# One core: the last feed-forward batch by token tiles, with its output formed in one product and one sum on VectorE

## The chip, the core and the metric

The kernel runs on one core of a Trainium2 chip. The metric is the time of one execution on the device, in microseconds; three runs of the kernel before gave 917.11 to 918.25, with a median of 917.55. The engines are TensorE (PE; PEld are its weight loads), VectorE (DVE), ScalarE (ACT), GpSimd (POOL) and SyncE (SP, which only issues transfers here).

## What is computed

The layer takes x of 16 batches x 256 tokens x 256 features, in float32. An attention block comes first; the change touches nothing of it. The feed-forward block is, cut to what matters:

```
mod = (silu(c) @ wmod).reshape(16, 6, 1, 256)       # per batch: sa, ca, ga, sb, cb, gb
h = layernorm(x) * (1 + cb) + sb                    # x: with the attention's output already added
weights = sigmoid(h @ router_weight + router_bias)  # all tokens are selected (K = 256 = S)
processed = gelu(h @ w1 + b1) @ w2 + b2             # 256 -> 1024 -> 256
x = x + gb * (h + processed * weights)
```

So the output of a token is x + gb·(h + w·(product + b2)), where w is the token's router weight and gb the batch's gate row (both b2 and gb are rows along the features). It can also be written as product·(w·gb) + [w·gb·b2 + gb·h + x].

## The kernel before

A batch is two token tiles (t = 0, 1; NT = 2) of 128 tokens, which lie on the 128 partitions. All of x stays in SBUF (x_sb). Each engine has a program of its own, written by hand in order, and engines meet at semaphores (`wait_ge`, `then_inc`). The time falls into a preparation, the attention, and from about 723 us the feed-forward over 16 batches b = 0 to 15 (B = 16), the middle ones in loops and the first and last written out.

A product in float32 accuracy is made of three matmuls (`three`), over values that are split into a rounded part and a remainder (act_hi and act_lo, w2_hi and w2_lo). For one batch:

- `up`: TensorE makes the first product, 1024 hidden features x 256 tokens, into banks 0 to 3, one bank for each group g of two blocks of hidden features (`up_part`).
- `gelus` on ScalarE: per block, the rounded activation act_hi and the full one act_full; two blocks are a group (semaphore f_act).
- `split_act` on VectorE: act_lo = act_full − act_hi, 512 columns a group (f_lo). `products` runs the four splits of a batch, and puts other work for later batches between them where there are such.
- `down` on TensorE: the second product, into bank 4 (tile 0) and bank 5 (tile 1). Groups are the outer loop, then the two blocks f, then the two tiles: 4 x 2 x 2 x 3 = 48 matmuls of 128x128 by 256. Its end raises f_down.
- `mix` on VectorE: f_sum = bank + b2 (per tile), rout_w = 0.5·(tanh + 1), which is the router weight, and f_mix = f_sum·rout_w + h2 (per tile); raises f_mixed.
- `finish` on GpSimd: f_gate = f_mix·gb (per tile; the row gb is in mod_g), f_out = f_gate + x (512 columns); raises f_done.
- `store` on SP: one transfer of both tiles, 256 KB, for a batch. At its end SP waits for all stores.

VectorE and GpSimd handle batch b−1 (`mix`, `finish`) while TensorE does `up(b)` and `down(b)`. For the last batch nothing follows: `mix(B - 1, 1)` and `finish(B - 1, 1, B // 2 - 1)` stand at the ends of the two programs. b2 and the gate row are loaded long before. The tiles h2, mod_g and f_out have two slots, for even and odd batches; the last batch has slot 1. In the trace, digits of names are left out (h for h2, w_lo for w2_lo, b_row for b2_row); wq_hl holds the rounded part of w2 here, and every matmul of `three` shows as lines 442 to 444.

Of the kernel before, what the change touches and what calls it, by code (L numbers as in the profile page):

```python
# [29 lines left out]
ALU = mybir.AluOpType  # L30

P = 128
B, S, D = 16, 256, 256
NH, QL, KL, DR, DN, DV = 16, 192, 64, 64, 128, 128
DFF = 1024
NT = S // P
# [6 lines left out]
NF = DFF // P  # L43
# [10 lines left out]
def adaln_layer(nc, x, wq_a, q_norm_w, wq_b, wkv_a, kv_norm_w, wkv_b, wo, router_w, router_b,  # L54
# [3 lines left out]
    with ExitStack() as ctx:  # L58
        def sb(name, shape, dt=F32, own=ctx):
            return own.enter_context(nc.sbuf_tensor(name, shape, dt))  # L60

        def sem(name):
            return ctx.enter_context(nc.semaphore(name))
# [3 lines left out]
        bank = [banks[:, i, :] for i in range(8)]  # L67


        x_sb = sb("x_sb", [P, B * NT * D])  # L70
# [13 lines left out]
        b2_row = sb("b2_row", [P, D])  # L84
# [4 lines left out]
        act_hi = sb("act_hi", [P, NF * S], F32R, t_ctx)  # L89
        act_lo = sb("act_lo", [P, NF * S], F32R, t_ctx)  # L90
        w2_lo = sb("w2_lo", [P, NF * D], F32R, t_ctx)
# [24 lines left out]
        mod_g = sb("mod_g", [P, 2, D])  # L116
        h2 = sb("h2", [P, 2, NT * D])
# [75 lines left out]
        w1_hi, w1_lo, w2_hi = wq_hi0, wq_lo0, wq_hl1  # L193
        rout_junk = sb("rout_junk", [P, NT, D])
        rout = sb("rout", [P, 2, NT])
        rout_t = sb("rout_t", [P, 2, NT])
        rout_w = sb("rout_w", [P, 2, NT])
        f_sum = sb("f_sum", [P, NT * D])
        f_mix = sb("f_mix", [P, NT * D])
        f_gate = sb("f_gate", [P, NT * D])  # L200
        f_out = sb("f_out", [P, 2, NT * D])

# [76 lines left out]
        ld_modg = [sem("ld_modg_even"), sem("ld_modg_odd")]  # L281
# [9 lines left out]
        f_tanh = sem("f_tanh")  # L291
        f_summed = sem("f_summed")
# [5 lines left out]
        f_lo = sem("f_lo")  # L298
        f_down = sem("f_down")
        f_mixed = sem("f_mixed")  # L300
        f_gated = sem("f_gated")
        f_done = sem("f_done")
        stored = [sem("stored_even"), sem("stored_odd")]
# [37 lines left out]
        def _(sp):  # L341
            sp.dma_start(ident[:, :], ident_in).then_inc(ld_ident, 16)
            x_rows = x.rearrange("b (t p) d -> p (b t) d", p=P)
            out_rows = out.rearrange("b (t p) d -> p (b t) d", p=P)
# [21 lines left out]
            for place, head in enumerate((1, 0)):  # L366
                for n, (half, g) in enumerate(RUNS):
                    row, d = place * DR + n * 16, DN + half * 32 + g * 16
# [38 lines left out]
            def next_h(b, slot):  # L407
                sp.wait_ge(f_h2, b + 1)
                load_h(b + 2, slot)

            def next_g(b, slot):
                sp.wait_ge(f_gated, b + 1)
                load_g(b + 2, slot)
# [10 lines left out]
                    next_g(2 * i + slot, slot)  # L424
                    store(2 * i + slot, slot)
            next_h(B - 3, 1)
            for b in range(B - 4, B):
                if b < B - 2:
                    next_g(b, b % 2)
                store(b, b % 2)  # L430
            for slot in range(2):
                sp.wait_ge(stored[slot], 16 * (B // 2))


        @block.tensor
        def _(pe):
# [16 lines left out]
            for k in range(KD):  # L453
                last = nc.tensor.transpose(bank[0][:, k * B:k * B + B], c_nat[:, k * P:k * P + P], ident[0:B, 0:B])
# [3 lines left out]
            for n in range(4):  # L458
                for k in range(KD):
                    last = mm(bank[7][:, n * B:n * B + B], wmod_nat[:, k, n * P:n * P + P], silu_t[:, k * B:k * B + B],  # L460
                              start=(k == 0), stop=(k == KD - 1))
# [287 lines left out]
            leave(pe, "tensor")  # L749


            def down(b, slot, first=False, last=False):

                if not first:
                    pe.wait_ge(f_summed, b)
                for g in range(NF // 2):
                    if first:
                        pe.wait_ge(f_w, NF // 2 + g + 1)
                    pe.wait_ge(f_lo, (NF // 2) * b + g + 1)
                    for f in (2 * g, 2 * g + 1):  # L760
                        for t in range(NT):
                            a = slice(f * S + t * P, f * S + t * P + P)
                            done = three(bank[4 + t][:, 0:D], (act_hi[:, a], act_lo[:, a]),
                                         (w2_hi[:, f * D:f * D + D], w2_lo[:, f * D:f * D + D]), f == 0, f == NF - 1)
                    if g == 1 and not last:
                        turn_h(b + 1, 1 - slot)
                done.then_inc(f_down, 1)

            def up(b):
                pe.wait_ge(f_hsplit, b + 1)  # L770
                for g in range(NF // 2):
                    pe.wait_ge(f_act, (b - 1) * (NF // 2) + g + 1)
                    up_part(b, g)

            down(0, 0, first=True)
            with pe.Fori(0, (B - 2) // 2) as i:
                for slot in range(2):
                    up(2 * i + 1 + slot)
                    down(2 * i + 1 + slot, 1 - slot)
            up(B - 1)  # L780
            down(B - 1, 1, last=True)


        @block.vector
        def _(dve):
            v = nc.vector
# [350 lines left out]
            def mix(b, slot):  # L1137

                dve.wait_ge(f_down, b + 1)
                if not isinstance(b, int) or b >= 1:  # L1140
                    dve.wait_ge(f_gated, b)
                for t in range(NT):
                    v.tensor_tensor(f_sum[:, t * D:t * D + D], bank[4 + t][:, 0:D], b2_row[:, :], ALU.add)
                dve.wait_ge(f_tanh, b + 1)
                last = v.tensor_scalar(rout_w[:, slot, :], rout_t[:, slot, :], 1.0, 0.5, ALU.add, ALU.mult)
                last.then_inc(f_summed, 1)
                dve.wait_ge(f_summed, b + 1)
                for t in range(NT):
                    last = v.scalar_tensor_tensor(out=f_mix[:, t * D:t * D + D], in0=f_sum[:, t * D:t * D + D],
                                                  scalar=rout_w[:, slot, t:t + 1], in1=h2[:, slot, t * D:t * D + D],  # L1150
                                                  op0=ALU.mult, op1=ALU.add)
                last.then_inc(f_mixed, 1)

            def products(b):

                split_act(b, 0)
                if not last_batches(b, 2):
                    variance(b + 2)
                split_act(b, 1)
                split_act(b, 2)  # L1160
                split_act(b, 3)
                if not last_batches(b, 1):
                    split_h(b + 1)
                if not last_batches(b, 2):
                    normed2(b + 2)
# [23 lines left out]
            feed(B - 3, 1)  # L1189
            feed(B - 2, 0)  # L1190
            feed(B - 1, 1, last=True)
            mix(B - 1, 1)


        @block.scalar
# [254 lines left out]
        def _(pool):  # L1450
            g = nc.gpsimd
# [143 lines left out]
            def finish(b, slot, before):  # L1595

                pool.wait_ge(f_mixed, b + 1)
                pool.wait_ge(ld_modg[slot], 16 * (before + 1))
                if not isinstance(before, int) or before:
                    pool.wait_ge(stored[slot], 16 * before)  # L1600
                for t in range(NT):
                    last = g.tensor_tensor(f_gate[:, t * D:t * D + D], f_mix[:, t * D:t * D + D], mod_g[:, slot, :], ALU.mult)
                last.then_inc(f_gated, 1)
                pool.wait_ge(f_gated, b + 1)
                g.tensor_tensor(f_out[:, slot, :], f_gate[:, :], x_sb[:, bass.ds(b * NT * D, NT * D)], ALU.add).then_inc(f_done, 1)
                pool.wait_ge(f_done, b + 1)
# [23 lines left out]
                two_steps(i)  # L1630
            two_steps(B // 2 - 2)
            finish(B - 2, 0, B // 2 - 1)
            finish(B - 1, 1, B // 2 - 1)


INS = ['L0_attn_hidden_states', 'L0_attn_wq_a', 'L0_attn_q_norm_w', 'L0_attn_wq_b', 'L0_attn_wkv_a', 'L0_attn_kv_norm_w',
# [33 lines left out]
```

## Time and profile before

| | |
|---|---|
| median of 3 runs | 917.55 us (917.11 to 918.25) |
| the profiled execution | 918.03 us, of which the span from the first to the last instruction 915.9 |
| TensorE matmuls busy | 877.7 us, 96% of the span |
| GpSimd, VectorE, ScalarE busy | 683.3, 632.8 and 625.4 us |
| granted TensorE clock, mean | 0.989 of full speed |

Busy shares are over the whole span; in the last microseconds they say nothing, and the timeline has to be read there. Times in the trace count from the start of the span.

### The profile page before, as it was taken

The numbers are of one execution on the slowest core, as the hardware profiler recorded it, in microseconds if no ns is written. First come the engines' busy times: TensorE is split into PE (matmuls) and PEld (weight loads), VectorE is DVE, ScalarE is ACT, GpSimd is POOL, SyncE is SP. The second block draws the span as 40 slices with busy tenths as digits, with TensorE's granted clock in tenths as the row PEclk, the third lists the DMA queues.
The fourth block names the chain that finished last, engine by engine and source line by source line (L and its number), as shares of the span: only waits on it lengthen the run. The fifth ranks groups of instructions, "written<-read, shape, count | busy, mean of one in ns | idle before, by whom it ended". The sixth has DMA issues, their size and how long they took to land.

```text
span 915.9 us, 24052 instructions
## 1 busy us (share of the span) xinstructions
PE 877.7 (96%) x6912; PEld 794.1 (87%) x6912; DVE 632.8 (69%) x2700; ACT 625.4 (68%) x2110; POOL 683.3 (75%) x885
## 2 busy tenths in 40 slices
PE   5699989999999999999999999999998999999996
PEld 4466578899989998999899989998997899999996
DVE  3747666768667676676676766766776687778873
ACT  2467668777777777777777777777776555555552
POOL 1643578888898888888988888888888366666662
PEclk9889999999999999999999999999999999999999
DMA  9800010000000000000000000000003022112111
GB/s 274 227 1 16 35 42 2 8 0 6 0 6 6 0 6 6 0 6 0 6 6 0 6 6 0 6 0 6 6 2 110 13 59 54 52 54 46 56 43 40
DMA packets 23856, 27.64 MB, mean 30 GB/s; under 512 B 2080, under 2 KB 20592, under 8 KB 23568
## 3 DMA queue, kind: packets, MB, share of 16 engines
q1 hardware_dynamic: 23264, 27.08, 10.5%
q0 software_dynamic: 32, 0.03, 0.1%
q8 instruction: 14, 0.23, 0.1%
q10 hardware_dynamic: 528, 0.15, 0.1%
q14 instruction: 18, 0.15, 0.1%
HBM read 22.99 MB, written 4.26 MB: 30 GB/s over the span
## 4 chain that ended last, share of the span: by engine, by line
PE 85%; DVE 4%; POOL 4%; SPq 3%; issue 2%; DMA 1%; ACT 1%; DVEq 0%; POOLq 0%; ACTq 0%
PE bank L613 18%; PE bank L442 10%; PE bank L641 10%; PE bank L443 9%; PE bank L444 9%; PE bank L624 9%; PE bank L592 3%; PE bank L598 3%; PE bank L599 3%; PE bank L593 3%; PE bank L594 3%; PE bank L493 1%; SPq L363 1%; DMA x_sb<-in_L_attn_hidden_states 1%; POOL probs L1521 1%
## 5 line engine op out<-in xcount | busy, mean ns | idle before, releaser
L1521 POOL TENSOR_TENSOR probs<-probs,row_inv 128x256 f32<-128x256 f32 (+1 forms) x256 | 210.3, 843 | 36.9 <-DVE row_inv L958 29.1
L1301 ACT ACTIVATE probs<-scored,row_min 128x128 f32<-128x128 f32 (+1 forms) x512 | 226.2, 445 | 1.9 <-DVE row_min L932 0.7
L930 DVE CUSTOM_DVE_ANT_0 scored<-bank,mask_pad 128x128 f32<-128x128 f32 x256 | 73.4, 287 | 115.4 <-issue 104.9
L1311 ACT ACTIVATE pt<-bank 128x384 f32<-128x384 f32 x128 | 62.9, 492 | 124.1 <-PE bank L624 124.1
L1509 POOL TENSOR_TENSOR query<-pe_rot,pe_cos 64x256 f32<-64x256 f32 x128 | 92.7, 724 | 24.0 <-ACT query L1291 17.5
L613 PE MATMUL bank<-key_t,query 128*128 (+2 forms) x512 | 109.1, 336 | 1.3 <-POOL query L1511 1.3
L932 DVE CUSTOM_DVE_ANT_0 scored<-bank,mask_pad 128x256 f32<-128x256 f32 x256 | 107.5, 420 | 0.0
L624 PE MATMUL bank<-ident,probs 128*128 128x128 f32 x768 | 105.6, 274 | 1.5 <-DVE pt L951 1.0
L624 PEld LDWEIGHTS bank<-ident,probs 128*128 128x128 f32 x768 | 90.2, 141 | 17.7 <-POOL probs L1521 5.7
L613 PE MATMUL bank<-key_sw,query 128*128 (+2 forms) x512 | 104.9, 328 | 0.0
L1506 POOL TENSOR_TENSOR pe_rot<-pe_rot,rope 128x256 f32<-128x256 f32 x128 | 95.9, 749 | 11.4 <-DVE pe_rot L943 9.0
L1511 POOL TENSOR_TENSOR query<-pe_rot,pe_cos 64x256 f32<-64x256 f32 x128 | 93.9, 733 | 10.0
L1301 ACT ACTIVATION_READ_ACCUMULATOR probs<-scored,row_min 128x1 f32 x512 | 96.8, 189 | 0.0
L641 PE MATMUL bank<-pt,lat_now 128*64 128x256 f32 (+1 forms) x1024 | 90.3, 329 | 0.0
L942 DVE TENSOR_TENSOR pe_cos<-bank,rope 128x256 f32<-128x256 f32 x128 | 54.4, 425 | 48.9 <-PE bank L599 37.1
L641 PEld LDWEIGHTS bank<-pt,lat_now 128*64 128x64 f32 x1024 | 64.1, 137 | 22.9
L592 PE MATMUL bank<-q_hi,wq_hi 128*128 128x256 f32 x256 | 83.2, 325 | 0.7 <-ACT query L1291 0.7
L613 PEld LDWEIGHTS bank<-key_sw,query 128*128 128x128 f32 x512 | 77.6, 192 | 6.7
L613 PEld LDWEIGHTS bank<-key_t,query 128*128 128x128 f32 x512 | 67.9, 191 | 7.7 <-issue 5.3
L442 PE MATMUL bank<-wq_hl,act_hi 128*128 128x256 f32 x256 | 73.5, 287 | 1.1 <-DVE act_lo L1060 1.0
L1060 DVE TENSOR_TENSOR act_lo<-act_full,act_hi 128x512 fp32r<-128x512 f32 x64 | 59.4, 930 | 21.8 <-ACT act_full L1426 21.5
L442 PE MATMUL bank<-wout_hi,o_hi 128*128 128x256 f32 x256 | 72.6, 283 | 1.6 <-DVE o_lo L962 1.6
(165 smaller groups left out, 2727.9 us busy)
## 6 DMA issues: line engine op xcount, KB each, us to landing
mod_h<-mod_rows SPq DMA_DIRECT2D x16, 256.0 KB, 3.6
out_x<-f_out SPq DMA_DIRECT2D x16, 256.0 KB, 2.2
x_sb<-in_L_attn_hidden_states SPq DMA_DIRECT2D x3, 1024.0 KB, 10.3
qn_t<-in_L_attn_wo SPq DMA_DIRECT2D x2, 1024.0 KB, 11.3
mod_g<-mod_rows SPq DMA_DIRECT2D x16, 128.0 KB, 3.0
gate_a<-mod_rows SPq DMA_DIRECT2D x16, 128.0 KB, 3.0
qn_t<-in_L_ffn_w SPq DMA_DIRECT2D x2, 1024.0 KB, 6.8
wqn_nat<-in_L_attn_wq_b SPq DMA_DIRECT2D x1, 1536.0 KB, 19.1
```

The source lines that it names most:

```text
L442: mm(out_ap, lh, rh, start=start, stop=False, **kw)
L443: mm(out_ap, ll, rh, start=False, stop=False, **kw)
L592: mm(dst[tile], wq_hi0[:, w[tile]], q_hi0[:, :], start=(tile == 0), stop=False, skip_group_check=True)
L613: last = mm(bank[1 + j][:, q0:q0 + n], query[:, p % 2, j * S + q0:j * S + q0 + P], key, start=(q0 == 0), stop=True, skip_group_check=True)
L624: last = nc.tensor.transpose(bank[3 + j][:, n * P:n * P + P], probs[:, p % 2, j, n * P:n * P + P], ident[:, :])
L641: last = mm(bank[5 + i // 2][64 * j:64 * j + 64, (i % 2) * S + S - n:(i % 2) * S + S], lat_now[:, k * KL:k * KL + KL], pt[:, i, j, c0:c0 + ...
L932: v.tensor_tensor_reduce(out=o[:, P:SCORE], in0=s[:, P:SCORE], in1=mask_pad[:, :], scale=-SCALE, scalar=3.0e38, op0=ALU.add, op1=ALU.min, ...
L1301: last = a(probs[:, p % 2, j, c], scored[:, p % 2, j, c], ACT.Exp, scale=-1.0, bias=row_min[:, p % 2, n:n + 1], accum_out=row_sum[:, p % 2 ...
L1506: g.tensor_tensor(pe_rot[:, p % 2, :], pe_rot[:, p % 2, :], rope[:, S:2 * S], ALU.mult).then_inc(pool_step, 1)
L1509: g.tensor_tensor(query[0:64, p % 2, S:2 * S], pe_rot[0:64, p % 2, :], pe_cos[0:64, p % 2, :], ALU.add).then_inc(pool_step, 1)
L1511: g.tensor_tensor(query[64:128, p % 2, 0:S], pe_rot[64:128, p % 2, :], pe_cos[64:128, p % 2, :], ALU.add).then_inc(a_query, 1)
L1521: last = g.tensor_tensor(part, part, inv[:, :, t:t + 1].broadcast_to([P, 2, n]), ALU.mult)
```

## The change

TensorE's last second product goes tile by tile (`down_last`): all four groups for tile 0, then all four for tile 1, each tile's end raising f_half. Waits for the splits stand in tile 0's part. VectorE's last `mix` becomes `finish_last`: behind the last split it makes rout_w, f_wg = gb·rout_w for both tiles, f_bw = f_wg·b2 and f_rest = f_bw + f_sum, and then per tile f_mix = bank·f_wg and f_out = f_mix + f_rest. GpSimd's last `finish` becomes f_gate = h2·gb and f_sum = f_gate + x, which need nothing of the second product (f_own). SP stores each tile by itself, 128 KB. Three tiles of 512 columns and five semaphores are new.

```diff
@@ -424,12 +432,15 @@
                     next_g(2 * i + slot, slot)
                     store(2 * i + slot, slot)
             next_h(B - 3, 1)
-            for b in range(B - 4, B):
+            for b in range(B - 4, B - 1):
                 if b < B - 2:
                     next_g(b, b % 2)
                 store(b, b % 2)
-            for slot in range(2):
-                sp.wait_ge(stored[slot], 16 * (B // 2))
+            for t in range(NT):
+                sp.wait_ge(f_done, B + t)
+                sp.dma_start(out_rows[:, (B - 1) * NT + t, :], f_out[:, 1, t * D:t * D + D]).then_inc(stored[1], 16)
+            sp.wait_ge(stored[0], 16 * (B // 2))
+            sp.wait_ge(stored[1], 16 * (B // 2 - 1 + NT))
 
 
         @block.tensor
@@ -749,7 +760,7 @@
             leave(pe, "tensor")
 
 
-            def down(b, slot, first=False, last=False):
+            def down(b, slot, first=False):
 
                 if not first:
                     pe.wait_ge(f_summed, b)
@@ -762,7 +773,7 @@
                             a = slice(f * S + t * P, f * S + t * P + P)
                             done = three(bank[4 + t][:, 0:D], (act_hi[:, a], act_lo[:, a]),
                                          (w2_hi[:, f * D:f * D + D], w2_lo[:, f * D:f * D + D]), f == 0, f == NF - 1)
-                    if g == 1 and not last:
+                    if g == 1:
                         turn_h(b + 1, 1 - slot)
                 done.then_inc(f_down, 1)
 
@@ -771,6 +782,19 @@
                 for g in range(NF // 2):
                     pe.wait_ge(f_act, (b - 1) * (NF // 2) + g + 1)
                     up_part(b, g)
+
+            def down_last():
+
+                b = B - 1
+                pe.wait_ge(f_summed, b)
+                for t in range(NT):
+                    for f in range(NF):
+                        if t == 0:
+                            pe.wait_ge(f_lo, (NF // 2) * b + f // 2 + 1)
+                        a = slice(f * S + t * P, f * S + t * P + P)
+                        done = three(bank[4 + t][:, 0:D], (act_hi[:, a], act_lo[:, a]),
+                                     (w2_hi[:, f * D:f * D + D], w2_lo[:, f * D:f * D + D]), f == 0, f == NF - 1)
+                    done.then_inc(f_half, 1)
 
             down(0, 0, first=True)
             with pe.Fori(0, (B - 2) // 2) as i:
@@ -778,7 +802,7 @@
                     up(2 * i + 1 + slot)
                     down(2 * i + 1 + slot, 1 - slot)
             up(B - 1)
-            down(B - 1, 1, last=True)
+            down_last()
 
 
         @block.vector
@@ -1151,6 +1175,31 @@
                                                   op0=ALU.mult, op1=ALU.add)
                 last.then_inc(f_mixed, 1)
 
+            def finish_last():
+
+                dve.wait_ge(f_tanh, B)
+                v.tensor_scalar(rout_w[:, 1, :], rout_t[:, 1, :], 1.0, 0.5, ALU.add, ALU.mult).then_inc(f_summed, 1)
+                dve.wait_ge(f_summed, B)
+                dve.wait_ge(ld_modg[1], 16 * (B // 2))
+                for t in range(NT):
+                    last = v.tensor_scalar(f_wg[:, t * D:t * D + D], mod_g[:, 1, :], rout_w[:, 1, t:t + 1], None, ALU.mult)
+                last.then_inc(f_weight, 1)
+                dve.wait_ge(f_weight, 1)
+                wide = b2_row[:, :].rearrange("p (a d) -> p a d", a=1).broadcast_to([P, NT, D])
+                v.tensor_tensor(f_bw[:, :].rearrange("p (t d) -> p t d", t=NT), f_wg[:, :].rearrange("p (t d) -> p t d", t=NT), wide,
+                                ALU.mult).then_inc(f_bias, 1)
+                dve.wait_ge(f_bias, 1)
+                dve.wait_ge(f_own, 1)
+                v.tensor_tensor(f_rest[:, :], f_bw[:, :], f_sum[:, :], ALU.add).then_inc(f_bias, 1)
+                dve.wait_ge(f_bias, 2)
+                dve.wait_ge(stored[1], 16 * (B // 2 - 1))
+                for t in range(NT):
+                    col = slice(t * D, t * D + D)
+                    dve.wait_ge(f_half, t + 1)
+                    v.tensor_tensor(f_mix[:, col], bank[4 + t][:, 0:D], f_wg[:, col], ALU.mult).then_inc(f_scaled_last, 1)
+                    dve.wait_ge(f_scaled_last, t + 1)
+                    v.tensor_tensor(f_out[:, 1, col], f_mix[:, col], f_rest[:, col], ALU.add).then_inc(f_done, 1)
+
             def products(b):
 
                 split_act(b, 0)
@@ -1189,7 +1238,7 @@
             feed(B - 3, 1)
             feed(B - 2, 0)
             feed(B - 1, 1, last=True)
-            mix(B - 1, 1)
+            finish_last()
 
 
         @block.scalar
@@ -1630,7 +1679,14 @@
                 two_steps(i)
             two_steps(B // 2 - 2)
             finish(B - 2, 0, B // 2 - 1)
-            finish(B - 1, 1, B // 2 - 1)
+            pool.wait_ge(ld_modg[1], 16 * (B // 2))
+            pool.wait_ge(f_summed, B - 1)
+            for t in range(NT):
+                last = g.tensor_tensor(f_gate[:, t * D:t * D + D], h2[:, 1, t * D:t * D + D], mod_g[:, 1, :], ALU.mult)
+            last.then_inc(f_gated, 1)
+            pool.wait_ge(f_gated, B)
+            pool.wait_ge(f_mixed, B - 1)
+            g.tensor_tensor(f_sum[:, :], f_gate[:, :], x_sb[:, (B - 1) * NT * D:B * NT * D], ALU.add).then_inc(f_own, 1)
```

On TensorE, the first seven of the 48 matmuls of the last second product (before, two tiles of three matmuls each for the first block, then the second block; now tile 0 alone, block by block; wq_hl and w_lo are the two parts of w2), before:

```order
L442 MATMUL bank<-wq_hl,act_hi 128x256 [waits f_lo,f_summed]
L443 MATMUL bank<-wq_hl,act_lo 128x256
L444 MATMUL bank<-w_lo,act_hi 128x256
L442 MATMUL bank<-wq_hl,act_hi 128x256
L443 MATMUL bank<-wq_hl,act_lo 128x256
L444 MATMUL bank<-w_lo,act_hi 128x256
L442 MATMUL bank<-wq_hl,act_hi 128x256
```

and now:

```order
L453 MATMUL bank<-wq_hl,act_hi 128x256 [waits f_lo,f_summed]
L454 MATMUL bank<-wq_hl,act_lo 128x256
L455 MATMUL bank<-w_lo,act_hi 128x256
L453 MATMUL bank<-wq_hl,act_hi 128x256 [waits f_lo]
L454 MATMUL bank<-wq_hl,act_lo 128x256
L455 MATMUL bank<-w_lo,act_hi 128x256
L453 MATMUL bank<-wq_hl,act_hi 128x256 [waits f_lo]
```

Before, 12 matmuls, both tiles and both blocks of a group, stand between two waits for f_lo; now a wait stands ahead of every 3, and a new group is needed after every 6. The rows of tile 1 come behind the 24 of tile 0 and wait for nothing.

On VectorE, behind the four splits of the last batch, up to the program's end, before:

```order
L1143 TENSOR_TENSOR f_sum<-bank,b_row 128x256 [waits f_gated,f_down]
L1143 TENSOR_TENSOR f_sum<-bank,b_row 128x256
L1145 TENSOR_SCALAR rout_w<-rout_t 128x2 [waits f_tanh]
L1149 SCALAR_TENSOR_TENSOR f_mix<-f_sum,rout_w,h 128x256 [waits f_summed]
L1149 SCALAR_TENSOR_TENSOR f_mix<-f_sum,rout_w,h 128x256
```

and now:

```order
L1181 TENSOR_SCALAR rout_w<-rout_t 128x2 [waits f_tanh]
L1185 TENSOR_SCALAR f_wg<-mod_g,rout_w 128x256 [waits ld_modg_odd,f_summed]
L1185 TENSOR_SCALAR f_wg<-mod_g,rout_w 128x256
L1189 TENSOR_TENSOR f_bw<-f_wg,b_row 128x512 [waits f_weight]
L1193 TENSOR_TENSOR f_rest<-f_bw,f_sum 128x512 [waits f_own,f_bias]
L1199 TENSOR_TENSOR f_mix<-bank,f_wg 128x256 [waits f_half,stored_odd,f_bias]
L1201 TENSOR_TENSOR f_out<-f_mix,f_rest 128x256 [waits f_scaled_last]
L1199 TENSOR_TENSOR f_mix<-bank,f_wg 128x256 [waits f_half]
L1201 TENSOR_TENSOR f_out<-f_mix,f_rest 128x256 [waits f_scaled_last]
```

Four rows that need no matmul of the second product have moved ahead of the wait for it, which is f_half now; two rows for each tile stand behind it.

On GpSimd, the end of its program, behind f_out of batch 14, before:

```order
L1602 TENSOR_TENSOR f_gate<-f_mix,mod_g 128x256 [waits ld_modg_odd,stored_odd,f_mixed,f_done]
L1602 TENSOR_TENSOR f_gate<-f_mix,mod_g 128x256
L1605 TENSOR_TENSOR f_out<-f_gate,x_sb 128x512 [waits f_gated]
```

and now:

```order
L1685 TENSOR_TENSOR f_gate<-h,mod_g 128x256 [waits f_summed,ld_modg_odd,f_done]
L1685 TENSOR_TENSOR f_gate<-h,mod_g 128x256
L1689 TENSOR_TENSOR f_sum<-f_gate,x_sb 128x512 [waits f_mixed,f_gated]
```

The three passes are as wide as before, but wait for f_mixed and f_summed of batch 14 instead of f_mixed of the last batch, so that they can follow the f_out of batch 14 directly.

## Rows read from the trace of the kernel before

**Rows 1.** The page: the span, and the chain that ended last by engine.
```profile
span 915.9 us, 24052 instructions
...
PE 85%; DVE 4%; POOL 4%; SPq 3%; issue 2%; DMA 1%; ACT 1%; DVEq 0%; POOLq 0%; ACTq 0%
```

**Rows 2.** Timeline of the end: start us, length us, instructions [idle before].
```profile
908.41 0.28 PE L444 MATMUL bank<-w_lo,act_hi 128*128 128x256 f32 x1
908.73 0.76 DVE L1143 TENSOR_TENSOR f_sum<-bank,b_row 128x256 f32<-128x256 f32 x2 [3.24 <-PE bank L444]
909.40 0.16 DVE L1145 TENSOR_SCALAR rout_w<-rout_t 128x2 f32<-128x2 f32 x1
909.59 0.88 DVE L1149 SCALAR_TENSOR_TENSOR f_mix<-f_sum,rout_w,h 128x256 f32<-128x256 f32 x2
910.61 1.40 POOL L1602 TENSOR_TENSOR f_gate<-f_mix,mod_g 128x256 f32<-128x256 f32 x2 [8.27 <-DVE f_mix L1149]
912.09 1.26 POOL L1605 TENSOR_TENSOR f_out<-f_gate,x_sb 128x512 f32<-128x512 f32 x1
913.37 0.37 SPq L417 DMA_DIRECT2D out_x<-f_out  x1
```

**Rows 3.** VectorE's groups by shape, feed-forward stage: busy us, mean ns.
```profile
L1038 DVE TENSOR_SCALAR h_n<-x_sb,f_rstd,f_shift 128x256 f32<-128x256 f32 x8 | 3.0, 412 | 0.4
```

**Rows 4.** Timeline of the last batch, VectorE's splits and ScalarE's last activation.
```profile
900.42 0.76 DVE L1060 TENSOR_TENSOR act_lo<-act_full,act_hi 128x512 fp32r<-128x512 f32 x1 [1.35 <-ACT act_full L1426]
901.88 1.01 DVE L1060 TENSOR_TENSOR act_lo<-act_full,act_hi 128x512 fp32r<-128x512 f32 x1 [0.70 <-ACT act_full L1426]
903.34 0.69 DVE L1060 TENSOR_TENSOR act_lo<-act_full,act_hi 128x512 fp32r<-128x512 f32 x1 [0.45 <-ACT act_full L1426]
904.79 0.69 DVE L1060 TENSOR_TENSOR act_lo<-act_full,act_hi 128x512 fp32r<-128x512 f32 x1 [0.77 <-ACT act_full L1426]
...
904.18 0.58 ACT L1426 ACTIVATE act_full<-bank,b_col 128x256 f32<-128x256 f32 x1
```

**Rows 5.** Timeline of TensorE: first matmul of the last second product.
```profile
902.88 0.28 PE L442 MATMUL bank<-wq_hl,act_hi 128*128 128x256 f32 x1
```

**Rows 6.** Timeline of GpSimd: its last pass for batch 14.
```profile
900.71 1.62 POOL L1605 TENSOR_TENSOR f_out<-f_gate,x_sb 128x512 f32<-128x512 f32 x1
```

**Rows 7.** Timeline of batch 14: splits on VectorE beside GpSimd's passes.
```profile
889.94 1.89 POOL L1602 TENSOR_TENSOR f_gate<-f_mix,mod_g 128x256 f32<-128x256 f32 x2
889.96 1.26 DVE L1060 TENSOR_TENSOR act_lo<-act_full,act_hi 128x512 fp32r<-128x512 f32 x1 [0.70 <-ACT act_full L1426]
891.91 1.62 POOL L1605 TENSOR_TENSOR f_out<-f_gate,x_sb 128x512 f32<-128x512 f32 x1
892.88 1.19 DVE L1060 TENSOR_TENSOR act_lo<-act_full,act_hi 128x512 fp32r<-128x512 f32 x1 [0.51 <-ACT act_full L1426]
```

**Rows 8.** Timeline of batch 0: a split, and the matmul that waited for it.
```profile
734.91 1.24 DVE L1060 TENSOR_TENSOR act_lo<-act_full,act_hi 128x512 fp32r<-128x512 f32 x1 [0.21 <-ACT act_full L1426]
...
736.20 0.39 PE L442 MATMUL bank<-wq_hl,act_hi 128*128 128x256 f32 x1 [0.69 <-DVE act_lo L1060]
```

**Rows 9.** DMA: a 64 KB store; then 911 to 916 us: busy tenths, the last store.
```profile
mod_rows<-mod_out SPq DMA_DIRECT2D x1, 64.0 KB, 1.9
...
DMA  0000000000000000000000000069999810000000
out_x<-f_out SPq DMA_DIRECT2D x1, 256.0 KB, 2.1
```

**Rows 10.** The chain that ended last, one idle piece of the attention's preparation.
```profile
101.63 1.67 issue
```

**Rows 11.** A long TensorE pause; two stretches: busy us, PEclk (granted clock), DMA.
```profile
41.31 0.41 PE L524 MATMUL bank<-ident,keys 128*128 128x128 f32 x2 [2.72 <-DVE key_t L874]
...
42.00:44.00 2.00, 1.76 (x4) 0.62 (x2) 1.90 (x9) 0.21 (x1) 1.02 (x1) 0.50 0.02 5
736.00:742.00 6.00, 5.45 (x44) 5.25 (x45) 5.71 (x13) 3.85 (x10) 5.33 (x5) 1.00 0.15 48
```

More of the change, by code:

```diff
@@ L201, in adaln_layer @@
         f_out = sb("f_out", [P, 2, NT * D])
+        f_wg = sb("f_wg", [P, NT * D])
+        f_bw = sb("f_bw", [P, NT * D])
+        f_rest = sb("f_rest", [P, NT * D])
         ld_ident = sem("ld_ident")
@@ L300, in adaln_layer @@
         f_mixed = sem("f_mixed")
+        f_half = sem("f_half")
+        f_own = sem("f_own")
+        f_weight = sem("f_weight")
+        f_bias = sem("f_bias")
+        f_scaled_last = sem("f_scaled_last")
         f_gated = sem("f_gated")
```

## The prediction

> **What bounds the kernel now.** I read the page first, then the end of the timeline, since every edit sits in the last of the 16 feed-forward batches. The chain that ended last is 85% TensorE, and VectorE and GpSimd have 4% each [rows 1]. So a few microseconds elsewhere count only where TensorE has nothing left to do, and one such place is the very end [rows 2]. There the last matmul starts at 908.41 us and ends 0.28 later, at 908.69. The rest is a strict relay: VectorE's f_sum pair from 908.73, rout_w, the f_mix pair until 910.47, GpSimd's f_gate pair from 910.61, its f_out from 912.09 to 913.35, and SP's store from 913.37. From the end of the last matmul to the issue of the store it is 913.37 − 908.69 = 4.68 us, with one engine at work at a time. The span ends at 915.9, 2.53 after the issue; the execution took 918.03, so 2.1 us lie outside the span. Against the median of 917.55 this execution is 0.48 long; I work out a difference in it and take it from the median.
>
> **What the change removes from that relay.** Four VectorE passes, a small one and three GpSimd passes become one product and one sum on VectorE, per token tile, and only those of the second tile stand behind the last matmul: 0.04 from matmul to VectorE (as 908.69 to 908.73), a product out of the accumulator bank, 0.03 to the next instruction that waits for it (rout_w ends at 909.56, f_mix starts at 909.59 [rows 2]), a sum, and 0.02 to SP. A 128x256 pass of VectorE takes 0.41 (412 ns for a scaled one [rows 3]; the f_sum pair, one input of which is a bank, took 0.76 overlapped [rows 2]). Nothing shows the sum of two tiles at this width; it lies between nothing and the 0.69 of the split at twice the width [rows 4], and I take 0.41, as equal widths cost alike here. New tail: 0.04 + 0.41 + 0.03 + 0.41 + 0.02 = 0.91. **Gain: 4.68 − 0.91 = 3.77 us.**
>
> **What the new loop order costs TensorE.** The second product keeps its 48 matmuls; they start at 902.88 [rows 5] and the last at 908.41, 47 steps of 0.118. Before, a group of 512 split columns (act_lo) fed 12 matmuls, 1.41 us of work. Now the first token tile goes through all four groups with 6 matmuls each, 0.71 us, while ScalarE and VectorE deliver groups at their old pace: act_lo starts at 901.88, 903.34 and 904.79, some 1.45 apart, the last as soon as ScalarE's last activation is through [rows 4]. TensorE takes group 0 at 902.88, group 1 at 903.58, wants group 2 at 904.30 and group 3 at about 905.0 to 905.3. Group 3 was ready at 905.48, without any cost because TensorE wanted it only at 907.1. Now TensorE waits for it.
>
> How late group 3 is depends on GpSimd. Before, it was idle from 902.33 (900.71 + 1.62 [rows 6]). Now it makes f_gate and f_sum from 902.4, a pair of 1.40 to 1.9 and a 512-wide one of 1.26 to 1.62 [rows 2, 6, 7], until 905.2 to 906.0. Beside such work a split took 1.26 and 1.19 [rows 7], and 1.01 where GpSimd ran beside its first half [rows 4, 6]; alone it took 0.69 [rows 4]. The last split now has a GpSimd pass beside it for at least its first 0.4 us, so I take 1.11 between 1.01 and 1.19: group 3 is ready at 905.90 (bounds 905.48 with no slowing and 906.05 at 1.26). The Trainium skill, page "GPSIMD Engine Reference", section "Key points", says that GpSimd shares its SBUF interfaces with VectorE and contends with VectorE instructions that have two SBUF inputs. A split is one, so the rule speaks against putting GpSimd's work here; the rows above have the price.
>
> From there: 0.05 until the matmul starts (in batch 0 a split ended at 736.15 and the matmul that waited started at 736.20, taking 0.39 [rows 8] where others take 0.28, so 0.10 more), 29 steps of 0.118 (group 3 of tile 0, then all of tile 1) = 3.42, and 0.28: the last matmul ends at 905.90 + 0.05 + 0.10 + 3.42 + 0.28 = 909.75 instead of 908.69. **Loss: 1.06 us** (0.64 to 1.21).
>
> **What is made during the product, and its cover.** Behind the last split VectorE makes rout_w (0.02 + 0.16), two scaled passes f_wg (0.76 as a pair), f_bw and f_rest (512 wide, 0.69 each as GpSimd is through by then), with four gaps of 0.03, then product and sum of tile 0 (0.41 + 0.03 + 0.41): 3.29 us, from 905.90 to 909.19. Tile 0's matmuls end about 907.0 and wait for VectorE, which harms nobody; tile 1's product can start at 909.79. So the cover is 0.6 us, and this work costs nothing; without it, what goes over falls on the end one for one. f_rest needs GpSimd's f_sum at about 907.5; it is there by 906.0. The gate row and the older store that VectorE newly waits for belong to the steps behind batch 13, two batches earlier, and are long there. Nothing else stands behind these waits on VectorE.
>
> **The stores.** SP issues the first at about 909.2 and the second at 909.75 + 0.91 = 910.66; an issue takes 0.37 [rows 2], so SP is free in time. The last transfer is 128 KB where it was 256 KB. The 256 KB landed 2.1 after issue in the end, and its data moved for some 7 slices of 0.125 us, about 0.85 [rows 9]. Half of it saves 0.43 at most; a 64 KB store still took 1.9 [rows 9], which says 0.2. I take 0.25, between 0 and 0.43. The page "DMA: Bandwidth & Descriptors" of the Trainium skill gives a store a fixed part of about 2.0 us and a part that grows with its bytes, at 436 GB/s; by that, an estimate, the half store would save 0.30 and splitting pays the fixed part twice. The first is paid under TensorE's second half.
>
> **Sum.** −3.77 + 1.06 − 0.25 = −2.96 us: 918.03 becomes 915.07, and the median 917.55 becomes **914.6 us**.
>
> **The rivals.**
> *GpSimd does not slow the last split.* Group 3 is ready at 905.48: 914.2. For it: a split beside the first GpSimd passes in the last batch took only 0.76 [rows 4]. Chance 0.15.
> *VectorE's preparation outlasts TensorE.* If f_bw and f_rest run at 1.26 instead of 0.69, the chain grows by 1.14, of which 0.6 is covered: 915.1. GpSimd would have to be at work until 908; the sum of its durations speaks against it. Chance 0.08.
> *The change does less than it says.* The chain of before holds an idle piece of 1.67 us in which an engine waited for nothing that the profile shows [rows 10]. One like it between the new short instructions would leave 916.3, within 0.2%. None stands in the tail of before. Chance 0.05.
> *Slower: the pauses cost TensorE its clock.* TensorE pauses up to 0.3 us before group 2 and 0.6 to 0.9 before group 3. After a pause of 2.72 us that ended at 41.31 the granted clock was 0.50, its lower level of 1.2 GHz [rows 11]. At half pace the last 30 matmuls would take 30 x 0.118 = 3.5 us longer: 918.1, slower than before. It decides from 2.96 us on, 25 matmuls at the low clock; over 0.2% slower needs 41 of them, nearly the whole product. Against it: the pause of 0.69 before 736.20 [rows 8], after which the clock stayed at 1.00 [rows 11]. The Trainium skill's "TensorE: Matmul & The Clock Gate", Part 1, has the same mechanism: idleness returns the engine to half rate; by that rule the pauses are a risk. Chance 0.04.
>
> **How the numbers follow.** My forecast has 0.68. Faster, same and slower are parted at 0.2% (1.8 us, about what a measurement of this kernel can tell from no change). The forecast and the first two rivals are faster, 0.91; the small gain and half of the clock's case fall within, 0.07; the rest is slower, 0.02. For the range I add the bounds: splits 914.2 to 914.7, store ± 0.25, the final sum at 0.69 instead of 0.41 (+0.28), the preparation 915.1, and the runs' spread of 0.5 around the median (917.11 to 918.25): 913.7 to 915.7.
>
> **What would show it.** In the changed kernel's tail: a TensorE pause of 0.6 to 0.9 us before the fourth group of tile 0 and none in tile 1; the last split near 1.1 us; last matmul's end near 909.75; two VectorE passes and 0.9 us from there to the second store's issue near 910.7; the end of the span near 913.0. Wrong would be: f_mix of tile 1 starting behind VectorE's own work rather than the matmul, GpSimd's f_sum later than 907, matmuls of tile 1 more than 0.118 apart, or a second store that lands later than 2.1 us after its issue.

## The result and the profile after

The changed kernel has a median of 915.55 us (913.14 to 917.88 in 10 runs), beside 917.62 (915.81 to 918.49 in 10 runs) of the kernel before. The ratio is 0.9970, with a 95% interval of 0.9958 to 0.9983: 1.6 to 3.9 us shorter, with 2.75 in between; the two medians lie 2.07 apart. The profiled execution took 915.75 us; its span is 913.6. These are the lines of the page that answer to [rows 1]: the span, and the chain that ended last by engine.

```profile
span 913.6 us, 24058 instructions
...
PE 85%; DVE 4%; POOL 3%; SPq 3%; issue 2%; ACT 2%; DMA 1%; ACTq 0%; DVEq 0%; POOLq 0%
```

The spread of single runs, several microseconds, is larger than the parts of this change, and goes with the mean granted clock (span 911.0 at 0.994, 915.8 at 0.986). So the parts are read inside one trace, as **the stretch**: from the start of the first matmul of the last second product to the issue of the last store. Before it is 913.37 − 902.88 = 10.49 us [rows 2, 5]. This is the timeline of the changed kernel (start us, length us, instruction, in square brackets the idle time before it and what ended it); f_out lines are VectorE's now, and matmuls are lines 453 to 455.

```profile
902.54 2.21 POOL L1685 TENSOR_TENSOR f_gate<-h,mod_g 128x256 f32<-128x256 f32 x2
902.99 0.28 PE L453 MATMUL bank<-wq_hl,act_hi 128*128 128x256 f32 x1
...
903.45 0.70 DVE L1084 TENSOR_TENSOR act_lo<-act_full,act_hi 128x512 fp32r<-128x512 f32 x1 [0.44 <-ACT act_full L1475]
...
904.83 1.27 POOL L1689 TENSOR_TENSOR f_sum<-f_gate,x_sb 128x512 f32<-128x512 f32 x1
904.91 1.74 DVE L1084 TENSOR_TENSOR act_lo<-act_full,act_hi 128x512 fp32r<-128x512 f32 x1 [0.76 <-ACT act_full L1475]
...
906.71 0.38 PE L453 MATMUL bank<-wq_hl,act_hi 128*128 128x256 f32 x1 [1.44 <-DVE act_lo L1084]
906.76 0.62 DVE L1185 TENSOR_SCALAR f_wg<-mod_g,rout_w 128x256 f32<-128x256 f32 x2
...
908.14 0.69 DVE L1193 TENSOR_TENSOR f_rest<-f_bw,f_sum 128x512 f32<-128x512 f32 x1
908.87 0.42 DVE L1199 TENSOR_TENSOR f_mix<-bank,f_wg 128x256 f32<-128x256 f32 x1
909.33 0.43 DVE L1201 TENSOR_TENSOR f_out<-f_mix,f_rest 128x256 f32<-128x256 f32 x1
...
910.23 0.28 PE L455 MATMUL bank<-w_lo,act_hi 128*128 128x256 f32 x1
910.54 0.43 DVE L1199 TENSOR_TENSOR f_mix<-bank,f_wg 128x256 f32<-128x256 f32 x1 [0.79 <-PE bank L455]
911.00 0.42 DVE L1201 TENSOR_TENSOR f_out<-f_mix,f_rest 128x256 f32<-128x256 f32 x1
911.45 0.34 SPq L441 DMA_DIRECT2D out_x<-f_out  x1
```

The stretch is 911.45 − 902.99 = 8.46 us, 2.03 shorter. The tail is what was forecast: the last matmul ends at 910.51 (910.23 + 0.28), f_mix and f_out take 0.43 and 0.42, and the store is issued 0.94 after that matmul, where it was 4.68. But that matmul ends 7.52 us after the first one's start, where it was 908.69 − 902.88 = 5.81: TensorE sat idle for 1.44 before its fourth group. The row to look at is the last split, act_lo at 904.91, which took 1.74 where it took 0.69 [rows 4]; GpSimd's f_sum began 0.08 ahead of it. From the issue to the end of the span it is 2.18 (913.63 − 911.45), where it was 2.56 (915.93 − 913.37); these two take the spans at two decimals, and the prediction's 2.53 came from the rounded span. The stores landed 1.7 us after their issue, by the DMA view of the last 5 us (number of issues, KB each, median us to landing):

```profile
out_x<-f_out SPq DMA_DIRECT2D x2, 128.0 KB, 1.7
```

### The profile page after: what moved, and what is told of

It reads as the page before. It is cut to its first block, busy times and chain, and to the rows that moved or that the text cites. A ratio compares the mean times of both kernels' runs of the same rounds, so it can differ in the third digit from the quotient of the medians.

```text
span 913.6 us, 24058 instructions
## 1 busy us (share of the span) xinstructions
PE 877.2 (96%) x6912; PEld 792.9 (87%) x6912; DVE 640.1 (70%) x2704; ACT 625.9 (69%) x2110; POOL 683.0 (75%) x885
## 4 chain that ended last, share of the span: by engine, by line
PE 85%; DVE 4%; POOL 3%; SPq 3%; issue 2%; ACT 2%; DMA 1%; ACTq 0%; DVEq 0%; POOLq 0%
PE bank L624 18%; PE bank L652 10%; PE bank L453 9%; PE bank L454 9%; PE bank L455 9%; PE bank L635 9%; PE bank L603 3%; PE bank L609 3%; PE bank L604 3%; PE bank L610 3%; PE bank L605 3%; PE bank L504 1%; SPq L371 1%; DMA x_sb<-in_L_attn_hidden_states 1%; POOL probs L1570 1%
```

## The experiments

Each kernel's edit is shown against the changed kernel, but for the third, which is shown against the kernel before. Names new in an edit are semaphores or tiles of the same shape as those they replace.

**1. GpSimd's part made earlier.** The theory after the result was that a VectorE split which begins inside a GpSimd pass does not run slower but waits until that pass ends. The rows fit that: f_sum ends at 904.83 + 1.27 = 906.10 and the split 0.55 later, at 906.65. To take the cause away, GpSimd's gate product and sum were put where it was idle, ahead of its `finish` for batch 14, and f_rest reads f_sum2:

```diff
             two_steps(B // 2 - 2)
+            pool.wait_ge(ld_modg[1], 16 * (B // 2))
+            pool.wait_ge(f_h2, B)
+            for t in range(NT):
+                last = g.tensor_tensor(f_gate2[:, t * D:t * D + D], h2[:, 1, t * D:t * D + D], mod_g[:, 1, :], ALU.mult)
+            last.then_inc(f_own, 1)
+            pool.wait_ge(f_own, 1)
+            g.tensor_tensor(f_sum2[:, :], f_gate2[:, :], x_sb[:, (B - 1) * NT * D:B * NT * D], ALU.add).then_inc(f_own, 1)
             finish(B - 2, 0, B // 2 - 1)
-            pool.wait_ge(ld_modg[1], 16 * (B // 2))
...
```

> The changed kernel, but GpSimd makes the last batch's gate product and sum two batches' steps earlier, while it is otherwise idle, ahead of its work for batch 14 and in tiles of their own. Measured from the start of the last second product's first matmul to the issue of the last store, the kernel before has 10.49 us and the changed one 8.46. Theory A (a VectorE split that begins inside a GpSimd pass waits for the end of that pass): the last split takes 0.70 instead of 1.74, TensorE's pause before the fourth group falls from 1.44 to about 0.4, and the stretch is 7.4 us; the execution is 1.0 us shorter than the changed kernel, 3.4 shorter than before. Rival B (the split is slow for another reason, the store of batch 14 or TensorE's and ScalarE's traffic): the split stays near 1.7 and the stretch at 8.5.

Its timeline, the first matmul, the last split, the matmul that waited for it and the last store:

```profile
901.86 0.28 PE L455 MATMUL bank<-wq_hl,act_hi 128*128 128x256 f32 x1
...
903.78 0.69 DVE L1086 TENSOR_TENSOR act_lo<-act_full,act_hi 128x512 fp32r<-128x512 f32 x1 [0.77 <-ACT act_full L1478]
...
904.53 0.38 PE L455 MATMUL bank<-wq_hl,act_hi 128*128 128x256 f32 x1 [0.39 <-DVE act_lo L1086]
...
909.28 0.34 SPq L443 DMA_DIRECT2D out_x<-f_out  x1
```

The split took 0.69, TensorE's pause fell from 1.44 to 0.39, and the stretch is 909.28 − 901.86 = 7.42 us, 1.04 less than the changed kernel's. The median of 10 runs was 914.35, the ratio to the kernel before 0.9963 (0.9950 to 0.9977). So it was GpSimd's work that held the split up, as theory A has it; rival B, a split slow for another reason, would have left it at 1.7. In its new place GpSimd's sum held up VectorE as well (a product of the router, rout_junk, took 1.50 there instead of 0.42), but TensorE did not feel it: its last second product began 9.99 us after the last split of batch 14 (901.86 − 891.87), where it was 10.00 before the change (902.88 [rows 5] − 892.88 [rows 7]).

**2. GpSimd's sum in two halves.** The first experiment says that GpSimd's work is the cause, not how it acts. This one leaves the same columns beside the same split, in two passes:

```diff
-            g.tensor_tensor(f_sum[:, :], f_gate[:, :], x_sb[:, (B - 1) * NT * D:B * NT * D], ALU.add).then_inc(f_own, 1)
+            for t in range(NT):
+                last = g.tensor_tensor(f_sum[:, t * D:t * D + D], f_gate[:, t * D:t * D + D],
+                                       x_sb[:, ((B - 1) * NT + t) * D:((B - 1) * NT + t + 1) * D], ALU.add)
+            last.then_inc(f_own, 1)
```

> The changed kernel with GpSimd's last pass, f_sum over 512 columns (1.27 us), as two passes of 256 columns. Theory A (whoever begins first holds the way, and the other waits until that pass ends): the last split begins after the first half, takes about 0.65 + 0.55 = 1.2 instead of 1.74, and the stretch from the first matmul of the last second product to the issue of the last store is about 7.9 us instead of 8.46; GpSimd's second half is the one that waits then. Rival C (both engines share the way in proportion while they overlap): the same columns are moved, the split stays near 1.7, the stretch at 8.4 to 8.5.

Its timeline; GpSimd's two passes are one row:

```profile
902.80 0.28 PE L453 MATMUL bank<-wq_hl,act_hi 128*128 128x256 f32 x1
...
904.65 1.87 POOL L1690 TENSOR_TENSOR f_sum<-f_gate,x_sb 128x256 f32<-128x256 f32 x2
904.73 1.20 DVE L1084 TENSOR_TENSOR act_lo<-act_full,act_hi 128x512 fp32r<-128x512 f32 x1 [0.76 <-ACT act_full L1475]
905.85 0.69 DVE L1181 TENSOR_SCALAR rout_w<-rout_t 128x2 f32<-128x2 f32 x1
...
905.98 0.38 PE L453 MATMUL bank<-wq_hl,act_hi 128*128 128x256 f32 x1 [0.90 <-DVE act_lo L1084]
...
910.73 0.34 SPq L441 DMA_DIRECT2D out_x<-f_out  x1
```

The split took 1.20, and the stretch is 910.73 − 902.80 = 7.93 us. The split ends at 905.93, 0.55 after GpSimd's first half, which took 0.73 (904.65 + 0.73 = 905.38). GpSimd's second half lost instead: the two passes took 1.87, where a pair of this width alone took 1.40 [rows 2]. In proportion (rival C) the split would have kept its 1.7; and f_sum in the changed kernel would have been slowed too, but it took 1.27, as a pass of 512 columns does alone (1.26 [rows 2]). So the pass that begins first is let through, and the other engine waits for its end. VectorE's rout_w, of two columns, met GpSimd's second half and took 0.69 instead of 0.15; it cost nothing, as VectorE still waited 0.25 for tile 1's matmuls. One run took 915.02 us.

**3. The loop order alone.** The kernel before, with only TensorE's last second product by tiles; `down_last` is that of the change, but raises f_down once, at its end:

```diff
-            down(B - 1, 1, last=True)
+            down_last()
```

> The kernel before with nothing but the new loop order of TensorE's last second product (tile 0 through all groups, then tile 1); old output passes, old GpSimd work, one store. GpSimd is idle at the last split, so it takes 0.69. Prediction's own working: TensorE pauses about 0.5 us before the fourth group, the last matmul ends 0.64 later, the stretch from the first matmul of the last second product to the issue of the last store is 10.49 + 0.64 = 11.1 us and the execution 0.6 longer than before. Rival (the loop order alone costs all of the 1.7 us seen in the changed kernel): 12.2 us.

Its timeline, with the last matmul too:

```profile
902.85 0.28 PE L442 MATMUL bank<-wq_hl,act_hi 128*128 128x256 f32 x1
...
904.77 0.69 DVE L1073 TENSOR_TENSOR act_lo<-act_full,act_hi 128x512 fp32r<-128x512 f32 x1 [0.77 <-ACT act_full L1439]
...
905.52 0.38 PE L442 MATMUL bank<-wq_hl,act_hi 128*128 128x256 f32 x1 [0.39 <-DVE act_lo L1073]
...
909.04 0.28 PE L444 MATMUL bank<-w_lo,act_hi 128*128 128x256 f32 x1
...
914.01 0.37 SPq L417 DMA_DIRECT2D out_x<-f_out  x1
```

Without GpSimd beside it the split took 0.69, TensorE paused 0.39, the last matmul ends at 909.32, 6.47 after the first one's start (5.81 before), and the stretch is 914.01 − 902.85 = 11.16 us: the order by itself costs 0.66 to 0.67. The ratio to the kernel before, 1.0005 (0.9994 to 1.0016), holds the 0.07% that 0.66 us are, and no difference as well; the trace decides. The rival, 12.2 us, is out.

**4. The old order under the new tail.** The changed kernel with groups outside and both tiles inside again:

```diff
-                for t in range(NT):
-                    for f in range(NF):
-                        if t == 0:
-                            pe.wait_ge(f_lo, (NF // 2) * b + f // 2 + 1)
+                for f in range(NF):
+                    pe.wait_ge(f_lo, (NF // 2) * b + f // 2 + 1)
+                    for t in range(NT):
...
-                    done.then_inc(f_half, 1)
+                        if f == NF - 1:
+                            done.then_inc(f_half, 1)
```

> The changed kernel with TensorE's last second product in the old order (groups outside, both tiles inside), all else as changed. Theory (the new order costs more than tile 0's earlier end gives): no pause of TensorE, since the fourth group is wanted 4.2 us after the first matmul and ready 3.7 after it; the last matmul ends 5.8 after the first begins; VectorE's four passes of 0.45 stand behind it, and the stretch to the issue of the last store is about 7.7 us instead of 8.46, the execution 0.8 shorter than the changed kernel. Rival (the order is worth what it promises, two of the four passes hidden): 0.9 longer than the changed kernel, 9.3 us.

Its timeline, from the first matmul to the last store:

```profile
903.19 0.28 PE L453 MATMUL bank<-wq_hl,act_hi 128*128 128x256 f32 x1
...
905.11 1.75 DVE L1084 TENSOR_TENSOR act_lo<-act_full,act_hi 128x512 fp32r<-128x512 f32 x1 [0.76 <-ACT act_full L1475]
...
908.35 0.69 DVE L1193 TENSOR_TENSOR f_rest<-f_bw,f_sum 128x512 f32<-128x512 f32 x1
908.73 0.28 PE L455 MATMUL bank<-w_lo,act_hi 128*128 128x256 f32 x1
909.08 0.43 DVE L1199 TENSOR_TENSOR f_mix<-bank,f_wg 128x256 f32<-128x256 f32 x1
...
910.79 0.34 SPq L441 DMA_DIRECT2D out_x<-f_out  x1
```

TensorE did not pause at all, though the split still took 1.75, and the last matmul ends at 909.01, 5.82 after the first one's start. VectorE's own preparation ends the wait now, if barely: f_mix of tile 0 starts right behind f_rest, at 909.08, where the last matmul would have let it start at about 909.05 (909.01 + 0.04). The stretch is 910.79 − 903.19 = 7.60 us, 0.86 less than the changed kernel's, and the ratio to the kernel before 0.9955 (0.9937 to 0.9972; median 914.78 of 5 runs). The rival, 9.3 us, is out. So beside a split that takes 1.74 the tile order, meant to end tile 0 early, costs more than it gives. That is not shown for a split of 0.69: experiment 1, with the tile order, has 7.42. No run has the old order with GpSimd's part early; an estimate from the traces is 7.57 (the last matmul's end at 5.82, 0.04, and 1.71 from f_mix at 909.08 to the issue at 910.79), so there the tile order would gain some 0.15.

**5. One store.** The changed kernel with both tiles in one store:

```diff
-            for t in range(NT):
-                sp.wait_ge(f_done, B + t)
-                sp.dma_start(out_rows[:, (B - 1) * NT + t, :], f_out[:, 1, t * D:t * D + D]).then_inc(stored[1], 16)
+            sp.wait_ge(f_done, B + 1)
+            sp.dma_start(out_rows[:, (B - 1) * NT:B * NT, :],
+                         f_out[:, 1, :].rearrange("p (t d) -> p t d", d=D)).then_inc(stored[1], 16)
```

> The changed kernel with both tiles of the last batch in one store of 256 KB behind the second tile, as the kernel before has it. The changed kernel has 2.17 us from the issue of its last store (128 KB) to the end of the span, the kernel before 2.53. Theory (the bytes of the last store cost, and the first store is free under TensorE's work): 2.5 us from issue to the end, so the change's two stores gain 0.36. Rival (a store costs its fixed time whatever its size): 2.2 us, and the split of the store gained nothing. The issue itself comes at the same place, 8.46 us after the first matmul of the last second product.

Its span from the page, and the first matmul and the store from its timeline:

```profile
span 914.2 us, 24057 instructions
```

```profile
903.16 0.28 PE L453 MATMUL bank<-wq_hl,act_hi 128*128 128x256 f32 x1
...
911.61 0.37 SPq L440 DMA_DIRECT2D out_x<-f_out  x1
```

The issue comes 911.61 − 903.16 = 8.45 us after the first matmul, at the same place. From the issue to the end of the span it is 914.17 − 911.61 = 2.56 us, as before the change; with two stores 2.18. So the smaller last store gains 0.38. One run took 916.33 us.

**6. Only the fourth group by tiles.** The changed kernel with the first three groups in the old order:

```diff
+                for f in range(NF - 2):
+                    pe.wait_ge(f_lo, (NF // 2) * b + f // 2 + 1)
+                    for t in range(NT):
...
+                pe.wait_ge(f_lo, (NF // 2) * b + NF // 2)
                 for t in range(NT):
-                    for f in range(NF):
-                        if t == 0:
-                            pe.wait_ge(f_lo, (NF // 2) * b + f // 2 + 1)
+                    for f in range(NF - 2, NF):
```

> The changed kernel with TensorE's last second product in the old order for the first three groups and tile by tile in the fourth group alone. No pause of TensorE (the fourth group is wanted 4.2 us after the first matmul), last matmul's end at 5.8, tile 0's end 0.7 earlier. If VectorE's own preparation, through at about 5.9 because the last split is still slowed to 1.74 by GpSimd, now sets the end, the stretch from the first matmul to the issue of the last store is 7.6 us as with the old order throughout. If TensorE still sets it, it is 6.9.

Its timeline:

```profile
902.43 0.28 PE L453 MATMUL bank<-wq_hl,act_hi 128*128 128x256 f32 x1
...
904.36 1.74 DVE L1089 TENSOR_TENSOR act_lo<-act_full,act_hi 128x512 fp32r<-128x512 f32 x1 [0.77 <-ACT act_full L1480]
...
907.59 0.69 DVE L1198 TENSOR_TENSOR f_rest<-f_bw,f_sum 128x512 f32<-128x512 f32 x1
907.96 0.28 PE L455 MATMUL bank<-w_lo,act_hi 128*128 128x256 f32 x1
908.31 0.42 DVE L1204 TENSOR_TENSOR f_mix<-bank,f_wg 128x256 f32<-128x256 f32 x1
...
910.01 0.34 SPq L441 DMA_DIRECT2D out_x<-f_out  x1
```

No pause; f_mix of tile 0 starts at 908.31, behind f_rest (907.59 + 0.69) and not behind a matmul. The stretch is 910.01 − 902.43 = 7.58 us: VectorE sets the end, as the first of the two expectations has it. One run took 914.31 us.

**7. All three together.** The sixth kernel's order, the first kernel's GpSimd, and rout_w and f_wg, taken out of `finish_last` as `weight_last`, ahead of the last batch's splits:

```diff
                 mix(b - 1, 1 - slot)
+                if last:
+                    weight_last()
                 products(b)
```

> Three edits together: the fourth group alone tile by tile, GpSimd's part of the last batch ahead of its work for batch 14, and VectorE's rout_w and f_wg ahead of the last batch's splits. Theory: last split 0.69 and through 2.6 us after the first matmul of the last second product, f_rest through at 4.1, no pause of TensorE, tile 0's end at 5.1, four VectorE passes in 1.7, last store issued at 6.9 us instead of 8.46 in the changed kernel and 10.49 before. The execution is 1.6 shorter than the changed kernel and about 4.0 shorter than before (0.4 of it from the smaller last store). Rival: the earlier work slows the splits or GpSimd's work for batch 14 so that TensorE's last second product begins later, and less than half of the 1.6 is left.

Its timeline, f_wg first:

```profile
899.69 1.60 DVE L1192 TENSOR_SCALAR f_wg<-mod_g,rout_w 128x256 f32<-128x256 f32 x2
...
902.81 0.28 PE L455 MATMUL bank<-wq_hl,act_hi 128*128 128x256 f32 x1
...
904.73 0.69 DVE L1091 TENSOR_TENSOR act_lo<-act_full,act_hi 128x512 fp32r<-128x512 f32 x1 [0.53 <-ACT act_full L1488]
...
906.05 0.69 DVE L1203 TENSOR_TENSOR f_rest<-f_bw,f_sum 128x512 f32<-128x512 f32 x1
908.05 0.42 DVE L1210 TENSOR_TENSOR f_mix<-bank,f_wg 128x256 f32<-128x256 f32 x1 [1.30 <-PE bank L457]
908.34 0.28 PE L457 MATMUL bank<-w_lo,act_hi 128*128 128x256 f32 x1
...
909.75 0.34 SPq L443 DMA_DIRECT2D out_x<-f_out  x1
```

The last split took 0.69, f_rest is through at 906.74 and VectorE waits 1.30 for tile 0's matmuls; the stretch is 909.75 − 902.81 = 6.94 us. That is 1.52 less than the changed kernel's and 3.55 less than before. The median of 5 runs is 913.71 us, the ratio to the kernel before 0.9952 (0.9939 to 0.9966): 4.4 us shorter (3.1 to 5.6), where 4.0 was expected. Set beside the change's own 0.9970 (0.9958 to 0.9983) the intervals overlap, so the times alone do not part the two; the stretches do. Of the rival there is a trace: f_wg took 1.60 for the pair beside GpSimd's f_gate, 0.62 in the changed kernel. But TensorE's last second product did not pause, and it began no later: 10.00 us after the last split of batch 14 began (902.81 − 892.81), as before the change.

## Why the prediction was right and where it was wrong

**The relay: right.** Gain forecast 3.77; measured 4.68 − 0.94 = 3.74. The second sum, which no row showed, took 0.42 beside the 0.41 taken.

**The loop order's cost: the wait foreseen, the split's time wrong in kind and size.** That TensorE would wait for the last split was right. The forecast was a loss of 1.06 with bounds of 0.64 and 1.21; measured 7.52 − 5.81 = 1.71. Its pieces held (0.06 from the split's end at 906.65 to the matmul at 906.71, that matmul 0.38, the steps of 0.118), except one: "I take 1.11 between 1.01 and 1.19" for the last split, bound 1.26. It took 1.74. Experiment 3 gives 0.66 for the order without GpSimd's part, near the lower bound; the other 1.05 is the split's wait, which experiment 1 took away.

The rows to do better were there. The splits that I read as slowed by half ended a fixed time after GpSimd's pass: f_out ends at 891.91 + 1.62 = 893.53 and the split at 894.07, 0.54 later [rows 7]; f_out ends at 902.33 and the split at 902.89, 0.56 later [rows 4, 6]. A duration above 0.69 only told how late in the pass the split had begun. And the bound of 1.26 was no bound in the trace of the kernel before: of its 64 splits (shortest, median and longest in ns in the first line), one in batch 0 took 1.72.

```profile
L1060 DVE TENSOR_TENSOR act_lo<-act_full,act_hi x64: 677/762/1721, 722.2 to 904.8; 128x512 fp32r<-128x512 f32 x64
...
738.84 1.61 POOL L1605 TENSOR_TENSOR f_out<-f_gate,x_sb 128x512 f32<-128x512 f32 x1
739.28 1.72 DVE L1060 TENSOR_TENSOR act_lo<-act_full,act_hi 128x512 fp32r<-128x512 f32 x1
```

It began early in an f_out that ended at 740.45, and ended 0.55 after that, at 741.00. In that trace 59 of the 64 splits begin inside a GpSimd pass. The 46 that find at least 0.14 of it left all end 0.54 to 0.55 after it; the other 13, with 0.06 left, take 0.68. With f_sum the split met the pass at its start. The Trainium skill's page "SBUF — State Buffer", section "SBUF: two separate sides", states it: the port pair that VectorE and GpSimd share is an exclusive lock, held for a whole instruction by the one that starts first, and a VectorE instruction with two SBUF inputs takes part in it. The traces agree, with 0.55 after 906.10 in the changed kernel and 1.20 in experiment 2. I had priced the contention as a slowing.

The order of events was also not what I had: GpSimd's f_gate pair took 2.21, not 1.40 to 1.9, as it in turn waited for splits, and so f_sum began at 904.83, at the worst moment. A pause before the third group was forecast up to 0.3; there was none, as the split at 903.45 met only the last 0.15 of f_gate's first pass (until 903.61) and took 0.70.

**The preparation and its cover: right.** Forecast 3.29 us and a cover of 0.6; measured 3.11 from 906.65 to 909.76, f_wg being 0.62 where I had 0.76, and VectorE waited 0.79 for tile 1. Late split and late matmul moved together, so the cover stayed.

**The stores: right in kind, low in size.** Forecast 0.25, measured 0.38, and experiment 5 gives all of it back. The Trainium skill's page "DMA: Bandwidth & Descriptors", section "Anatomy of one DMA — SWDGE (gpsimd) path", has the split into about 2.0 us and the bytes at 436 GB/s that the prediction quotes, for transfers that GpSimd issues; by it, an estimate, 0.30 would have been saved. The stores here are issued by SP, and one of 128 KB landed 1.7 after its issue, under that fixed part; the measured 0.38 decides.

**The sum.** Forecast −2.96; from the traces −2.03 − 0.38 = −2.41, which the late split explains (3.74 + 0.38 − 1.71). The median, 915.55, lies 0.95 above the forecast and inside 913.7 to 915.7; the ratio's interval, 1.6 to 3.9 us, holds both numbers. That it stayed inside is in part luck: with the loss as measured and all else as forecast the sum gives 915.25 (914.6 + 1.71 − 1.06), 0.5 beyond the 914.7 set aside for the split, and inside only by the room left for other terms.

**The rivals.** That GpSimd does not slow the split was the opposite of what happened. Preparation outlasting TensorE did not happen in the changed kernel, but did, beside the slow split, as soon as TensorE's pause was gone: by 0.03 in experiment 4, and in experiment 6, where tile 0 ends earlier. No idle piece of the kind in [rows 10] appeared. The pause of 1.44, longer than those that I had allowed, cost no clock; this is the stretch behind it, with busy times of the five engines, granted clock (1.00), DMA share and rate:

```profile
906.70:910.60 3.90, 3.80 (x30) 3.60 (x30) 2.94 (x8) 0.00 (x0) 0.00 (x0) 1.00 0.00 0
```

## What to carry to other kernels

Work moved into an idle engine's gap is not free when its passes hold up those of the engine that feeds the critical one, as GpSimd's did VectorE's here; ask which instruction begins first, and price the loser from the end of the winner's pass (here plus 0.55, for a pass of 0.69 alone), not at a mean slowing. Reordering a product so that one output tile ends early moves its need for the last input earlier too: check when that input is ready (here 3.7 us after the start, wanted at 2.1 in the new order and at 4.2 in the old). A long gap of an engine early in the program (GpSimd's before batch 14) is the better place for work that needs nothing late.

## What the runs showed of the hardware

- A VectorE split (two inputs in SBUF, 512 columns), begun inside a GpSimd pass of which at least 0.14 was left, ended 0.54 to 0.56 after that pass did; 0.69 is its time alone. A GpSimd pass that began behind a split waited likewise (f_gate 2.21 for the pair instead of 1.40).
- VectorE's scaled copy with one input (f_wg) took 0.35 a pass alone, 0.62 for an overlapped pair, and 1.60 for the pair beside GpSimd's f_gate in experiment 7. With rout_w in experiment 2 (0.69 instead of 0.15) that fits the same exclusion for these passes with one input, but was not tested by itself.
- A 128 KB store at the end of the program took 0.38 us less from issue to end than one of 256 KB.
